# Gates first in stage one, the last expert in fp32 by token tile, retrieval ordered by tile: a fused transformer block on 8 cores

## The chip, the cores and the metric

One Trainium2 chip, 8 cores, each with its own sequence of 256 tokens and width 128; all weights are on every core and the cores exchange nothing. The time is the device time of the slowest core in microseconds (us). In a profile a core has a span, from its first to its last instruction, and each core's clock starts with its own first instruction.

## The reference

For one sequence x (256 x 128), with LN a layer norm without weights:

```python
def ffn(x):                      # "stage": attention, then 8 gated experts
    q, k, v = x @ Wq + bq, x @ Wk + bk, x @ Wv + bv
    a = softmax(q @ k.T * 128**-0.5) @ v @ Wo + bo
    x = x + a                                            # z in the kernel
    gates = softmax(x @ Wg + bg)                         # 256 x 8
    hmid = relu(einsum('sh,ehd->sed', x, W1) + b1)       # "up": 8 x (128 -> 512)
    eout = einsum('sed,edh->seh', hmid, W2) + b2         # "down": 8 x (512 -> 128)
    return x + einsum('se,seh->sh', gates, eout)

def retrieve(x):                 # causal the other way: only s > t, with a decay
    scores = (x * q_scale) @ (x * k_scale).T
    return (scores * sigmoid(decay_logit) ** max(s - t - 1, 0) * (s > t)) @ x * out_scale

x = x + 0.5 * ffn(LN(x))         # stage one   (k = 0)
x = x + retrieve(LN(x))          # retrieval
x = x + 0.5 * ffn(LN(x))         # stage two   (k = 1)
```

## The kernel before, in words

Five engines run five instruction lists written out by hand; semaphores order them, and each engine works its own list strictly in order. A stage has attention and then 16 "pairs" p = 0 to 15: a pair is two of the four 128-blocks of an expert's 512 hidden units, so expert e has pairs 2e and 2e+1. A pair has an up (128 -> 256 hidden units for 256 tokens, into one of four PSUM banks), a relu on ScalarE (line 544) and a down that adds into the expert's PSUM bank. `LAG = 4`: TensorE issues up(p) and then down(p - 4) (lines 483 to 491).

**Precision.** A matmul in plain fp32 counts as two instructions on TensorE (lines 346, 395). The other way splits each operand in a high part, rounded to fp32r, and a low part, the rest, and does three fp32r matmuls (lines 359, 360, 365 for up; 407, 408, 411 for down). `MODE` says which pair's down is whole (fp32) and which is split. Before: pairs 0 to 3 and 15 of stage one and pair 15 of stage two are whole; in stage one the ups of pairs 0 to 3 are whole too. A split needs hi(p), a cast of the relu's output on ScalarE (551) or VectorE (679), and lo(p), a subtraction on VectorE (686), which also frees the bank. The weights' high parts come from casts on ScalarE (501) placed by `CASTS_AT` behind the relus of given pairs, their low parts from subtractions on GpSimd (851); experts 0 and 1, which stage one does in fp32, get their high parts for stage two by a DMA issued on GpSimd (842), after expert 7's load.

**Gates.** The logits are a matmul behind up(0). VectorE adds the bias, takes the maximum and shifts (691 to 696), ScalarE takes the exponential (555), VectorE sums, inverts and multiplies (701 to 707), TensorE transposes (423, at p = 3), ScalarE copies out (559, behind the relu of pair 2 by `GATES_EVAC_AT`). SyncE then stores the gate rows to DRAM (261), waits for them, issues two loads that broadcast them to all partitions (265), and behind these, on the same queue, the load of expert 7's weights (268) and of the decay shapes (269). Per expert VectorE multiplies the down's result by its gate (716) and adds it (729, 733). In stage one it splits z into high and low (666, 668) and forms the residual facc (672) between the shift and the sum of the gates.

**End of a stage.** The sums are transposed back by matmuls with the identity: facc and the last expert's gated result are added by accumulation in PSUM (430, 438), and for the retrieval a second pair of matmuls with a centring matrix gives centred columns (434, 442, 443). The retrieval then: batch statistics of both token tiles (760, 608), variance and key scale (762, 766), centred rows (753), scores (452), masked and scaled scores (771), products with the centred rows (456), sum onto x with the row scale (774, 782), statistics of the next norm (603, 608, 613), centred rows of tile 1 (619), the inverse root on GpSimd (838), u (621, 507). Stage two's attention starts with the transposes of u (288).

Of the kernel before, what the change touches and what calls it, by code (L numbers as in the profile page):

```python
# [26 lines left out]
LAG = 4  # L27
NU = 4
# [16 lines left out]
GATES_T_AT = (3, 4)  # L45
GATES_EVAC_AT = (2, 2)
# [5 lines left out]
MODE = ((WHOLE,) * WHOLE_UP + (IN_BANK,) * (NPAIR - 1 - WHOLE_UP) + (WHOLE,),  # L52
        (IN_SBUF,) * (NPAIR - 1) + (WHOLE,))
# [7 lines left out]
W_HALF = PAIR * P  # L61
# [8 lines left out]
def macaron(nc, x, experts, attn_weights, params, identity, decay_shapes, out, gate_rows):  # L70
    ctx = ExitStack()
    with ctx:
# [6 lines left out]
        def sem(name):  # L79
# [59 lines left out]
        xc = sb("xc", [P, TL, P])  # L139
        qk_scale = sb("qk_scale", [P, 1])  # L140
# [20 lines left out]
        context_ps = (up_ps[3][:, 0:P], side[0][:, 0:P])  # L161

# [29 lines left out]
        end_sum_done, end_gate_done, fold_ready, x_done = (  # L192
            sem(n) for n in ("end_sum_done", "end_gate_done", "fold_ready", "x_done"))
        centerT_ready, rq_done, rk_done, xs_done = (
            sem(n) for n in ("centerT_ready", "rq_done", "rk_done", "xs_done"))
# [32 lines left out]
        def down_of(k, p):  # L228

            return down_ready, NPAIR * k + p + 1  # L230
# [45 lines left out]
        def _(pe):  # L276
# [104 lines left out]
            def down(k, p):  # L381
                e = p // PPE
                if p % PPE == 0:

                    if e >= 4:
                        pe.wait_ge(sum_done, (NE - 2) * k + e - 3)
                    if e == 3:

                        pe.wait_ge(gT_done, k + 1)
# [36 lines left out]
            def fold(k):  # L426

                for t in (1, 0):
                    pe.wait_ge(end_sum_done, TL * k + TL - t)
                    pe.matmul(fold_ps[t], facc[:, tile(t)], ident, start=True, stop=False)  # L430
                    if k == 0 and t == 1:

                        pe.wait_ge(center_set, 1)
                        pe.matmul(center_ps[1], center[:, :], facc[:, tile(1)], start=True, stop=False)

                for t in (1, 0):
                    pe.wait_ge(end_gate_done, TL * k + TL - t)
                    pe.matmul(fold_ps[t], end_gated[:, tile(t)], ident, start=False, stop=True).then_inc(fold_ready, 1)
                if k == 0:
                    for t in (1, 0):  # L440
                        if t == 0:
                            pe.matmul(center_ps[0], center[:, :], facc[:, tile(0)], start=True, stop=False)
                        pe.matmul(center_ps[t], center[:, :], end_gated[:, tile(t)], start=False, stop=True
                                  ).then_inc(centerT_ready, 1)

            def retrieval():
# [6 lines left out]
                for n, (s, t) in enumerate(RETRIEVED):  # L453
                    pe.wait_ge(pT_done, n + 1)
                    pe.wait_ge(center_done, 1 + TL - s)
# [18 lines left out]
            for k in range(PHASES):  # L474
# [8 lines left out]
                for p in range(NPAIR + LAG):  # L483
                    if p < NPAIR:
                        up(k, p)
                    if k == 0 and p == 0:
                        logits(k)
                    if p == GATES_T_AT[k]:
                        gates_T(k)
                    if p >= LAG:  # L490
                        down(k, p - LAG)
                fold(k)
                if k == 0:
                    retrieval()

        @block.scalar
        def _(act):
            def cast_w_hi(e, n):
                act.wait_ge(w_in[e], 16)
                cols = slice(0, W_HALF if (e, n) == (NE - 1, 1) else HID)  # L500
                act.copy(whi[:, e, n, cols], wraw[:, e, n, cols]).then_inc((w1hi_done, w2hi_done)[n][e], 1)  # L501

            def attention(k):

                act.wait_ge(rstd_done, 2 * k + 1)
                act.wait_ge(center_done, (1, 2 + TL)[k])
                act.activation(u[:, 1, :], xc[:, 1, :], ACT.Copy, scale=rstd[:, 2 * k, 1:2]).then_inc(u1_done, 1)
# [57 lines left out]
            for k in range(PHASES):  # L565
# [19 lines left out]
                if k == 0:  # L585
# [9 lines left out]
                    for t in (1, 0):  # L595
                        act.wait_ge(center_done, 1 + TL - t)
# [3 lines left out]
        def _(dve):  # L600
            def norm_stats(n, t):

                dve.bn_stats(stats[:, n, t, :], xs[:, t, :]).then_inc(stat_done, 1)

            def row_moments(n):
                for i, t in enumerate((1, 0) if n else (0, 1)):
                    dve.wait_ge(stat_done, TL * n + i + 1)
                    last = dve.bn_aggr(mv[:, n, t, :], stats[:, n, t, :])
                last.then_inc(var_done, 1)
                dve.wait_ge(var_done, n + 1)  # L610

            def plus_eps(n):
                dve.tensor_scalar(var_eps[:, n, :], mv[:, n, :, 1], EPS, None, ALU.add).then_inc(eps_done, 1)

            def normalise(n):

                row_moments(n)
                plus_eps(n)
                dve.tensor_scalar(xc[:, 1, :], xs[:, 1, :], mv[:, n, 1, 0:1], None, ALU.subtract).then_inc(center_done, 1)
                dve.wait_ge(rstd_done, n + 1)  # L620
# [89 lines left out]
            def gate(k, e):  # L710

                G = (NE - 1) * k + e
                dve.wait_ge(down_ready, NPAIR * k + PPE * (e + 1))
# [6 lines left out]
            def add(k, e):  # L720
# [4 lines left out]
                if e >= 1:  # L725
                    dve.wait_ge(sum_done, (NE - 2) * k + e)
                if e < NE - 2:
                    so_far = zF if k and e == 0 else facc
                    dve.tensor_tensor(facc[:, :], gated[e % 4], so_far[:, :], ALU.add).then_inc(sum_done, 1)
                else:  # L730

                    for t in (1, 0):
                        dve.tensor_tensor(facc[:, tile(t)], gated[e % 4][:, tile(t)], facc[:, tile(t)], ALU.add
                                          ).then_inc(end_sum_done, 1)

            def finish(k):
                e = NE - 1

                dve.wait_ge(down_ready, NPAIR * (k + 1))
                for t in (1, 0):  # L740
                    dve.scalar_tensor_tensor(out=end_gated[:, tile(t)], in0=down_ps[e % 4][:, tile(t)],
                                             scalar=pcol[:, COL_B2 + e:COL_B2 + e + 1], in1=gbc[:, e, tile(t)],
                                             op0=ALU.add, op1=ALU.mult).then_inc(end_gate_done, 1)
# [8 lines left out]
            def center_rows(t):  # L752
                dve.tensor_scalar(xc[:, t, :], fold_ps[t], mv[:, 1, t, 0:1], 0.5, ALU.subtract, ALU.mult).then_inc(center_done, 1)

            def retrieval():


                for n, t in enumerate((1, 0)):
                    dve.wait_ge(fold_ready, n + 1)
                    dve.bn_stats(stats[:, 1, t, :], fold_ps[t]).then_inc(stat_done, 1)  # L760
                row_moments(1)
                dve.tensor_scalar(var_eps[:, 1, :], mv[:, 1, :, 1], 0.25, EPS, ALU.mult, ALU.add).then_inc(eps_done, 1)
                dve.wait_ge(dmask_done, 1)
                center_rows(1)
                dve.wait_ge(eps_done, 2)
                dve.reciprocal(key_scale[:, :], var_eps[:, 1, :]).then_inc(key_scale_done, 1)
                center_rows(0)
                dve.wait_ge(key_scale_done, 1)
                for n, (s, t) in enumerate(RETRIEVED):
                    dve.wait_ge(rsc_ready, n + 1)  # L770
                    dve.scalar_tensor_tensor(out=pT[:, n, :], in0=rsc_ps[n], scalar=key_scale[:, s:s + 1], in1=dmask[:, n, :],
                                             op0=ALU.mult, op1=ALU.mult).then_inc(pT_done, 1)
                dve.wait_ge(rstd_done, 2)
                dve.tensor_scalar(row_scale[:, :], rstd[:, 1, :], pcol[:, COL_OSCALE:COL_OSCALE + 1], None, ALU.mult
                                  ).then_inc(row_scale_done, 1)

                for n, t in enumerate((1, 0)):
                    dve.wait_ge(r_ready, n + 1)
                    if n == 0:
                        dve.wait_ge(row_scale_done, 1)  # L780
                        dve.wait_ge(xs_done, TL)
                    dve.scalar_tensor_tensor(out=xs[:, t, :], in0=r_ps[t], scalar=row_scale[:, t:t + 1], in1=xs[:, t, :],
                                             op0=ALU.mult, op1=ALU.add).then_inc(rx_done, 1)
                for n, t in enumerate((1, 0)):
                    dve.wait_ge(rx_done, n + 1)
# [137 lines left out]
```

## Time and profile before

| | us |
|---|---|
| median of 3 runs | 84.07 (84.06 to 84.38) |
| the profiled execution | 84.45 |
| its span, slowest core (5) | 82.7 |
| spans of the eight cores | 79.3 to 82.7 |

| engine | busy on core 5 | share |
|---|---|---|
| TensorE, matmul | 75.4 us | 91% |
| VectorE | 55.2 us | 67% |
| ScalarE | 52.7 us | 64% |
| GpSimd | 25.5 us | 31% |

A busy share is an average over stages that are bound by different things: TensorE is at 100% in stage two and waits at a few places elsewhere. A row of a timeline gives the start of an instruction (or of a run of equal ones) in us from the span's start, its duration, engine, line, operation, output and inputs, the count, and in brackets how long the engine was idle before and which instruction ended that. Durations of matmuls contain a modelled tail, so the pitch from start to start is what counts for a stream.

### The profile page before, as it was taken

The page shows a single profiled execution, that of the slowest core. Times are in us where ns is not written, and L with a number is a line of the kernel's source. Part 1 is how long each engine was busy: PE and PEld are TensorE (multiplying, and loading weights), DVE is VectorE, ACT ScalarE, POOL GpSimd, SP SyncE. Part 2 cuts the span into 40 slices and gives each one's busy share as a digit, 9 for nine tenths or more (in the row PEclk, how much of TensorE's full clock was granted, in tenths as well). Part 3 has the DMA queues.
Part 4 walks back from the last instruction along what each step waited for, and adds up shares of the span by engine and source line. Part 5 has one row for each costly group of instructions (what it writes and reads, how often), then busy time and mean ns, then how long its engine had stood idle before and what let it go on. Part 6 is the DMA issues. An engine that isn't in the chain of part 4 may idle for free.

```text
span 82.7 us, 1580 instructions; the slowest of 8 cores (79.3 to 82.7 us)
## 1 busy us (share of the span) xinstructions
PE 75.4 (91%) x549; PEld 71.2 (86%) x549; DVE 55.2 (67%) x148; ACT 52.7 (64%) x131; POOL 25.5 (31%) x30
## 2 busy tenths in 40 slices
PE   4999999906999999999999969999999999999980
PEld 4998979605899999999998949899999999999950
DVE  1446734992088658797979836653858589999960
ACT  2435636964996999999306034714999999998000
POOL 1051003992999619499903120000000000000000
PEclk9999999999579999999999999999999999999999
DMA  1979999820099974910000000000003910000001
GB/s 11 269 180 198 311 319 327 317 81 8 4 61 198 394 298 83 392 48 0 0 0 0 0 0 0 0 8 0 0 4 131 319 65 0 0 0 0 4 0 63
DMA packets 2919, 8.46 MB, mean 102 GB/s; under 512 B 464, under 2 KB 864, under 8 KB 2912
## 3 DMA queue, kind: packets, MB, share of 16 engines
q1 hardware_dynamic: 2336, 7.23, 30.2%
q0 software_dynamic: 288, 1.05, 4.0%
q10 hardware_dynamic: 288, 0.09, 0.4%
q8 instruction: 4, 0.07, 0.3%
q14 instruction: 3, 0.02, 0.1%
HBM read 8.22 MB, written 0.15 MB: 101 GB/s over the span
## 4 chain that ended last, share of the span: by engine, by line
PE 79%; DVE 11%; issue 4%; POOLq 1%; POOL 1%; ACT 1%
PE up_ps L359 9%; PE up_ps L365 8%; PE up_ps L360 8%; PE down_ps L395 8%; PE down_ps L407 8%; PE down_ps L408 7%; PE down_ps L411 7%; PE up_ps L280 7%; PE down_ps L305 2%; DVE facc L672 2%; DVE zlo L668 2%; PE down_ps L318 1%; PE up_ps L346 1%; PE down_ps L326 1%; PE up_ps L326 1%
## 5 line engine op out<-in xcount | busy, mean ns | idle before, releaser
L851 POOL TENSOR_TENSOR wlo<-wraw,whi 128x512 fp32r<-128x512 f32 (+1 forms) x16 | 20.0, 1279 | 9.7 <-ACT whi L501 8.6
L544 ACT ACTIVATE hF<-up_ps,pcol 128x256 f32<-128x256 f32 x42 | 17.1, 469 | 2.8 <-PE up_ps L365 2.8
L359 PE MATMUL up_ps<-zhi,wlo 128*128 128x256 f32 x56 | 17.0, 305 | 0.0
L360 PE MATMUL up_ps<-zhi,whi 128*128 128x256 f32 x56 | 15.9, 285 | 0.0
L365 PE MATMUL up_ps<-zlo,whi 128*128 128x256 f32 x56 | 15.8, 286 | 0.0
L407 PE MATMUL down_ps<-hhi,wlo 128*128 128x256 f32 x52 | 14.7, 283 | 0.0
L408 PE MATMUL down_ps<-hhi,whi 128*128 128x256 f32 x52 | 14.6, 281 | 0.0
L411 PE MATMUL down_ps<-hlo,whi 128*128 128x256 f32 x52 | 14.6, 280 | 0.0
L280 PE MATMUL up_ps<-zeros 128*128 128x256 f32 x59 | 11.3, 336 | 1.2 <-DVE zeros L788 1.2
L686 DVE TENSOR_TENSOR hlo<-hF,hhi 128x512 fp32r<-128x512 f32 x15 | 10.3, 689 | 3.0 <-ACT hhi L551 2.6
L359 PEld LDWEIGHTS up_ps<-zhi,wlo 128*128 128x128 f32 x56 | 10.8, 193 | 0.4
L360 PEld LDWEIGHTS up_ps<-zhi,whi 128*128 128x128 f32 x56 | 10.8, 193 | 0.2
L365 PEld LDWEIGHTS up_ps<-zlo,whi 128*128 128x128 f32 x56 | 10.7, 193 | 0.0
L280 PEld LDWEIGHTS up_ps<-zeros 128*128 128x128 f32 x59 | 9.3, 230 | 1.2 <-DVE zeros L788 1.2
L407 PEld LDWEIGHTS down_ps<-hhi,wlo 128*128 128x128 f32 x52 | 9.8, 188 | 0.0
L408 PEld LDWEIGHTS down_ps<-hhi,whi 128*128 128x128 f32 x52 | 9.8, 188 | 0.0
L411 PEld LDWEIGHTS down_ps<-hlo,whi 128*128 128x128 f32 x52 | 9.8, 188 | 0.0
L686 DVE TENSOR_TENSOR hlo<-up_ps,hhi 128x512 fp32r<-128x512 f32 x11 | 7.6, 688 | 3.1 <-ACT hhi L551 2.2
L544 ACT ACTIVATE up_ps<-up_ps,pcol 128x256 f32<-128x256 f32 x22 | 8.9, 442 | 0.8 <-PE up_ps L365 0.7
L501 ACT CAST whi<-wraw 128x512 fp32r<-128x512 f32 (+1 forms) x12 | 6.9, 594 | 1.5 <-DMA wraw<-experts 1.5
L395 PE MATMUL down_ps<-hF,wraw 128*128 128x256 f32 x24 | 7.2, 432 | 0.0
L551 ACT CAST hhi<-hF 128x512 fp32r<-128x512 f32 x11 | 6.8, 622 | 0.3
(133 smaller groups left out, 117.5 us busy)
## 6 DMA issues: line engine op xcount, KB each, us to landing
wraw<-experts SPq DMA_DIRECT2D x8, 512.0 KB, 10.8
gbc<-gate_rows SPq DMA_DIRECT2D x4, 512.0 KB, 5.5
whi<-experts POOLq DMA_DIRECT2D x2, 512.0 KB, 4.6
shp<-decay_shapes SPq DMA_DIRECT2D x1, 384.0 KB, 8.5
wattn<-attn_weights SPq DMA_DIRECT2D x1, 260.0 KB, 3.0
xs<-x_rows SPq DMA_DIRECT2D x1, 128.0 KB, 2.5
out_rows<-xs SPq DMA_DIRECT2D x1, 128.0 KB, 1.7
ident_t<-identity ACTq DMA_DIRECT2D x1, 64.0 KB, 2.7
```

Source lines behind the costliest of these rows:

```text
L280: pe.matmul(up_ps[2][:, 0:SEQ], zeros[:, 0:P], zeros[:, :], start=True, stop=True)
L359: pe.matmul(dst, w1lo[:, e, tile(d)], zhi[:, :], start=True, stop=False)
L360: pe.matmul(dst, w1hi[:, e, tile(d)], zhi[:, :], start=False, stop=False)
L365: last = pe.matmul(pair_bank(k, p)[:, i * SEQ:(i + 1) * SEQ], w1hi[:, e, tile(d)], zlo[:, :], start=False, stop=True)
L395: last = pe.matmul(dst, wraw[:, e, 1, tile(d)], kept(k, p)[:, i * SEQ:(i + 1) * SEQ], start=(d == 0), stop=(d == DQ - 1))
L407: pe.matmul(dst, w2lo[:, e, tile(d)], hhi[:, slot(k, p), cols], start=(d == 0), stop=False)
L408: pe.matmul(dst, w2hi[:, e, tile(d)], hhi[:, slot(k, p), cols], start=False, stop=False)
L411: last = pe.matmul(dst, w2hi[:, e, tile(d)], hlo[:, slot(k, p), cols], start=False, stop=(d == DQ - 1))
L501: act.copy(whi[:, e, n, cols], wraw[:, e, n, cols]).then_inc((w1hi_done, w2hi_done)[n][e], 1)
L544: act.activation(h, up, ACT.Relu, bias=pcol[:, COL_B1 + n:COL_B1 + n + 1]).then_inc(relu_done, 1)
L686: dve.tensor_tensor(hlo[:, slot(k, p), :], h, hhi[:, slot(k, p), :].bitcast(F32), ALU.subtract).then_inc(lo_done, 1)
L851: pool.tensor_tensor(wlo[:, e, n, cols], wraw[:, e, n, cols], whi[:, e, n, cols].bitcast(F32), ALU.subtract).then_inc((w1lo_done, w2lo_don ...
```

## The change

- Stage one on TensorE: up(0), logits, up(1), then up(2), down(0), up(3), down(1), the transposes of the gates, up(4), down(2), up(5), down(3), up(6), and from there up(p), down(p - 3). Before, up(p), down(p - 4), with the transposes behind up(3).
- VectorE finishes the gates before it splits z and forms the residual. ScalarE copies the transposed gates out behind relu 3 instead of 2; the casts of experts 4 to 7 stand at other pairs, expert 7's first now behind pair 8 and its second is dropped.
- The last expert's down is fp32 for both its pairs in both stages, done by token tile: tile 1's four matmuls of 128 columns, then tile 0's, each into a bank of its own (`end_down`). Pair 14 needs no hi and lo, expert 7's second matrix no cast and no split.
- At the end of stage one VectorE adds the gated result and facc (`total`) and TensorE folds the total in one matmul instead of two. In stage two the fold still adds in PSUM.
- The retrieval goes tile by tile: statistics and key scale of tile 1, statistics of tile 0, first product, key scale of tile 0, and so on; the next norm's statistics of tile 1 stand ahead of tile 0's addition. The centred rows move from VectorE to ScalarE (with half the mean from GpSimd), the row scale from VectorE to GpSimd.

```diff
 LAG = 4
+FIRST_LAG = 3
+WHOLE_LAG = 2
-GATES_T_AT = (3, 4)
-GATES_EVAC_AT = (2, 2)
+GATES_T_AT = 4
+GATES_EVAC_AT = (3, 2)
-MODE = ((WHOLE,) * WHOLE_UP + (IN_BANK,) * (NPAIR - 1 - WHOLE_UP) + (WHOLE,),
-        (IN_SBUF,) * (NPAIR - 1) + (WHOLE,))
+MODE = ((WHOLE,) * WHOLE_UP + (IN_BANK,) * (NPAIR - PPE - WHOLE_UP) + (WHOLE,) * PPE,
+        (IN_SBUF,) * (NPAIR - PPE) + (WHOLE,) * PPE)
-CASTS_AT = {0: ((3, 0),), 1: ((3, 1),), 2: ((4, 0), (4, 1)), 3: ((5, 0),), 4: ((5, 1),),
-            5: ((6, 0),), 6: ((6, 1),), 9: ((7, 0),), 10: ((7, 1),)}
+CASTS_AT = {0: ((3, 0),), 1: ((3, 1),), 2: ((4, 0), (4, 1)), 3: ((5, 0), (5, 1)),
+            5: ((6, 0),), 6: ((6, 1),), 8: ((7, 0),)}
...
+            def end_down(k):
+                e = NE - 1
+                pe.wait_ge(*bank_free(k, NPAIR + 2))
+                pe.wait_ge(sum_done, (NE - 1) * k + e - 3)
                 for t in (1, 0):
+                    for d in range(DQ):
+                        p = e * PPE + d // PAIR
+                        if t == 1 and d % PAIR == 0:
+                            pe.wait_ge(relu_done, PAIR * (NPAIR * k + p + 1))
+                        cols = slice(d % PAIR * SEQ + t * P, d % PAIR * SEQ + (t + 1) * P)
+                        last = pe.matmul(end_ps[t], wraw[:, e, 1, tile(d)], kept(k, p)[:, cols], start=(d == 0), stop=(d == DQ - 1))
+                    last.then_inc(end_ready, 1)
+            def fold_totals():
+                pe.wait_ge(center_set, 1)
+                for n, t in enumerate((1, 0)):
+                    pe.wait_ge(total_done, n + 1)
+                    pe.matmul(center_ps[t], center[:, :], total[:, tile(t)], start=True, stop=True).then_inc(centerT_ready, 1)
+                    pe.matmul(fold_ps[t], total[:, tile(t)], ident, start=True, stop=True).then_inc(fold_ready, 1)
...
+                    up(k, 0)
+                    logits(k)
+                    up(k, 1)
+                    for p in range(WHOLE_LAG, WHOLE_UP + WHOLE_LAG):
+                        if p == GATES_T_AT:
+                            gates_T(k)
                         up(k, p)
+                        down(k, p - WHOLE_LAG)
+                    for p in range(WHOLE_UP + WHOLE_LAG, WHOLE_UP + FIRST_LAG):
+                        up(k, p)
+                    for p in range(WHOLE_UP + FIRST_LAG, NPAIR + FIRST_LAG):
+                        if p < NPAIR:
+                            up(k, p)
+                        if p < NPAIR - PPE + FIRST_LAG:
+                            down(k, p - FIRST_LAG)
+                end_down(k)
...
-                    for t in (1, 0):
-                        act.wait_ge(center_done, 1 + TL - t)
+                    for n, t in enumerate((1, 0)):
+                        act.wait_ge(half_mean_done, n + 1)
+                        act.activation(xc[:, t, :], fold_ps[t], ACT.Identity, bias=half_mean[:, t:t + 1], scale=0.5).then_inc(xc_done, 1)
                         act.activation(xs[:, t, :], fold_ps[t], ACT.Copy, scale=0.5).then_inc(xs_done, 1)
...
             def retrieval():
+                fold_moments(1)
+                key_scaled(1)
                 dve.wait_ge(dmask_done, 1)
+                fold_moments(0)
+                weigh(0)
+                key_scaled(0)
+                weigh(1)
+                weigh(2)
+                add_retrieved(1)
+                center_rows(2)
+                add_retrieved(0)
+                plus_eps(2)
...
                 gate_shift(k)
                 if k == 0:
+                    gate_sum(k)
+                    gate_norm(k)
                     split_z()
                     residual()
...
+            for n, t in enumerate((1, 0)):
+                pool.wait_ge(var_done, TL + n + 1)
+                pool.tensor_scalar(half_mean[:, t:t + 1], mv[:, 1, t, 0:1], -0.5, None, ALU.mult).then_inc(half_mean_done, 1)
+                pool.wait_ge(eps_done, n + 2)
+                pool.tensor_tensor(rstd[:, 1, t:t + 1], var_eps[:, 1, t:t + 1], mhalf[:, 0:1], ALU.pow).then_inc(rstd_done, 1)
+                pool.wait_ge(rstd_done, n + 2)
+                pool.tensor_scalar(row_scale[:, t:t + 1], rstd[:, 1, t:t + 1], pcol[:, COL_OSCALE:COL_OSCALE + 1], None, ALU.mult
+                                   ).then_inc(row_scale_done, 1)
             inverse_std(2)
```

## Rows read from the trace of the kernel before

**Rows 1.** Cores view: span and mean granted TensorE clock of two cores.

```profile
core 2: 80.6 us, clock 1.000
...
core 5: 82.7 us, clock 0.979
```

**Rows 2.** Windows view, core 5: stretch, length, busy time and instructions by engine, clock.

```profile
core 5: us, PE busy (x) PEld busy (x) DVE busy (x) ACT busy (x) POOL busy (x), PEclk, DMA share, GB/s
...
19.27:24.50 5.23, 5.23 (x24) 4.61 (x25) 1.43 (x3) 4.81 (x12) 3.85 (x4) 0.67 0.33 17
```

**Rows 3.** Timeline of core 5 around the gates of stage one.

```profile
13.64 2.84 PE L346 MATMUL up_ps<-zF,wraw 128*128 128x256 f32 x12
13.73 5.46 POOL L851 TENSOR_TENSOR wlo<-wraw,whi 128x512 fp32r<-128x512 f32 x4 [7.13 <-ACT whi L501]
...
14.23 0.80 DVE L696 TENSOR_TENSOR lsh<-lg,nlmx 128x16 f32<-128x16 f32 x1
...
15.27 1.38 DVE L668 TENSOR_TENSOR zlo<-zF,zhi 128x256 fp32r<-128x256 f32 x1
...
18.37 0.84 DVE L707 TENSOR_TENSOR gts<-lex,lrc 128x16 f32<-128x16 f32 x1
...
19.27 0.38 PE L423 MATMUL down_ps<-ident_t,gts 128*8 128x128 f32 x2 [2.79 <-DVE gts L707]
```

**Rows 4.** Waits of TensorE on core 1, then on core 6: us, times, longest.

```profile
PE down_ps L423 <- DVE gts L707: 2.6, 1, 2.6
...
PE down_ps L423 <- DVE gts L707: 1.0, 1, 1.0
```

**Rows 5.** Core 5, end of stage one: timeline of two engines, then the chain.

```profile
36.64 0.69 DVE L686 TENSOR_TENSOR hlo<-up_ps,hhi 128x512 fp32r<-128x512 f32 x1
...
38.11 0.68 DVE L686 TENSOR_TENSOR hlo<-up_ps,hhi 128x512 fp32r<-128x512 f32 x1
...
37.37 0.28 PE L359 MATMUL up_ps<-zhi,wlo 128*128 128x256 f32 x1
...
38.07 0.28 PE L407 MATMUL down_ps<-hhi,wlo 128*128 128x256 f32 x1
...
41.08 0.86 PE down_ps L395 x4
```

**Rows 6.** Timeline of ScalarE on core 5, stage one's first pairs.

```profile
15.70 0.83 ACT L544 ACTIVATE hF<-up_ps,pcol 128x256 f32<-128x256 f32 x2
16.42 0.61 ACT L501 CAST whi<-wraw 128x512 fp32r<-128x512 f32 x1
16.93 0.85 ACT L544 ACTIVATE hF<-up_ps,pcol 128x256 f32<-128x256 f32 x2
...
19.69 0.36 ACT L559 COPY gT<-down_ps 8x256 f32<-8x256 f32 x1 [1.91 <-PE down_ps L423]
```

**Rows 7.** Timeline of core 2: the gates' copy and the load of expert 7.

```profile
18.47 0.36 ACT L559 COPY gT<-down_ps 8x256 f32<-8x256 f32 x1
...
21.03 0.43 SPq L268 DMA_DIRECT2D wraw<-experts  x1
```

**Rows 8.** Line view of expert 7's load (L268): issue to landing, core 4, then 1.

```profile
DMA to landing us min/median/max: 5.8/5.8/5.8
...
DMA to landing us min/median/max: 8.3/8.3/8.3
```

**Rows 9.** Timeline of core 5: issue of that load, and who waited for it.

```profile
22.36 0.43 SPq L268 DMA_DIRECT2D wraw<-experts  x1
...
30.73 1.28 POOL L842 DMA_DIRECT2D whi<-experts  x2 [2.62 <-DMA wraw<-experts]
```

**Rows 10.** Timeline of core 5: end of the retrieval.

```profile
47.28 0.69 POOL L838 TENSOR_TENSOR rstd<-var_eps,mhalf 128x2 f32<-128x2 f32 x1 [2.60 <-DVE var_eps L613]
...
48.01 0.35 DVE L621 TENSOR_SCALAR u<-xs,mv,rstd 128x128 f32<-128x128 f32 x1 [0.62 <-POOL rstd L838]
```

**Rows 11.** Timeline and chain of core 5: end of the kernel.

```profile
78.15 0.86 PE down_ps L395 x4
...
79.98 0.55 DVE L749 SCALAR_TENSOR_TENSOR xs<-down_ps,xs 128x128 f32<-128x128 f32 x2 [0.32 <-PE down_ps L438]
```

More of the change, by code:

```diff
@@ L139, in macaron @@
         xc = sb("xc", [P, TL, P])
+        xcn = sb("xcn", [P, P])
+        half_mean = sb("half_mean", [P, TL])
+        total = sb("total", [P, SEQ])
         qk_scale = sb("qk_scale", [P, 1])
@@ L424, in gates_T @@
                 last.then_inc(gT_ready, 1)
-            def fold(k):
+            def end_down(k):
+                e = NE - 1
+                pe.wait_ge(*bank_free(k, NPAIR + 2))
+                pe.wait_ge(sum_done, (NE - 1) * k + e - 3)
                 for t in (1, 0):
-                    pe.wait_ge(end_sum_done, TL * k + TL - t)
-                    pe.matmul(fold_ps[t], facc[:, tile(t)], ident, start=True, stop=False)
-                    if k == 0 and t == 1:
-                        pe.wait_ge(center_set, 1)
-                        pe.matmul(center_ps[1], center[:, :], facc[:, tile(1)], start=True, stop=False)
-                for t in (1, 0):
-                    pe.wait_ge(end_gate_done, TL * k + TL - t)
-                    pe.matmul(fold_ps[t], end_gated[:, tile(t)], ident, start=False, stop=True).then_inc(fold_ready, 1)
[L439 to L444, printed above, removed]
@@ L725, in add, with finish @@
                 if e >= 1:
[L726 to L736, printed above, removed]
-                e = NE - 1
[L739 to L743, printed above, removed]
+                    dve.wait_ge(sum_done, (NE - 1) * k + e)
+                so_far = zF if k and e == 0 else facc
+                dve.tensor_tensor(facc[:, :], gated[e % 4], so_far[:, :], ALU.add).then_inc(sum_done, 1)
+            def finish(k, t):
+                e = NE - 1
+                turn = TL * k + TL - t
+                dve.wait_ge(end_ready, turn)
+                dve.scalar_tensor_tensor(out=end_gated[:, tile(t)], in0=end_ps[t],
+                                         scalar=pcol[:, COL_B2 + e:COL_B2 + e + 1], in1=gbc[:, e, tile(t)],
+                                         op0=ALU.add, op1=ALU.mult).then_inc(end_gate_done, 1)
+                if k == 0:
+                    dve.wait_ge(end_gate_done, turn)
+                    dve.wait_ge(sum_done, NE - 1)
+                    dve.tensor_tensor(total[:, tile(t)], end_gated[:, tile(t)], facc[:, tile(t)], ALU.add).then_inc(total_done, 1)
             def last_rows():
@@ L750, in last_rows @@
                                              op0=ALU.mult, op1=ALU.add).then_inc(x_done, 1)
-            def center_rows(t):
-                dve.tensor_scalar(xc[:, t, :], fold_ps[t], mv[:, 1, t, 0:1], 0.5, ALU.subtract, ALU.mult).then_inc(center_done, 1)
-            def retrieval():
[L758 to L762, printed above, removed]
-                dve.wait_ge(dmask_done, 1)
[L764 to L785, printed above, removed]
-                    norm_stats(2, t)
@@ L790, in _ @@
             for t in range(TL):
-                norm_stats(0, t)
+                norm_stats(0, t, xs[:, t, :])
+            for t in range(TL):
+                row_moments(0, t)
+            plus_eps(0)
+            center_rows(0)
             normalise(0)
@@ L827, in _ @@
                 add(k, NE - 2)
-                finish(k)
+                for t in (1, 0):
+                    finish(k, t)
                 if k == 0:
@@ L844, in split_w_lo @@
             def split_w_lo(e):
-                for n in range(2):
-                    cols = slice(0, W_HALF if (e, n) == (NE - 1, 1) else HID)
+                for n in range(1 if e == NE - 1 else 2):
                     if e in DMA_CASTS:
```

111 lines of the change are left out of this document (70 added, 41 removed).

## Prediction

> **What bounds the kernel now.** I read the spans of the cores first: core 5 ends last, at 82.7 us, core 2 at 80.6 [rows 1]. Then the page's slices: TensorE is busy almost everywhere and its granted clock is full except in two slices. The windows view gives that place on core 5: 19.27 to 24.50, mean granted clock 0.67, so partly at 1.2 and partly at 2.4 GHz [rows 2]. The timeline shows what came before: TensorE has issued its last fp32 up matmul by 16.5, then waits 2.79 us for the gates' transpose (line 423), because VectorE does the split of z (zlo) and the residual (facc) before it normalises the gates, which end at 19.21 (18.37 + 0.84) [rows 3]. So stage one holds a stall of 2.8 us and, on cores 5 and 7, some 1.6 us of slow clock after it (two fp32 downs in 1.60 and 1.18 us against 0.86, and pairs at 0.21 us a matmul). Cores 2, 3, 4 and 6 waited only 1.0 to 1.2 us there and kept the clock; core 1 waited 2.6 and kept it too [rows 4]. From the last down matmul of stage one, which ends at 41.94 on core 5 (41.08 + 0.86 [rows 5]), 40.8 us follow to the end of the span, nearly all TensorE's. The question is where 41.94 goes.
>
> **Gates first.** By [rows 3] TensorE is free at about 16.3 (12 instructions at 0.215 from 13.64). In its new order it then has two fp32 downs, of four instructions and 0.86 us each [rows 5], before the transpose: free at 18.0. VectorE: lsh ends at 15.03, the exponential, lsm and lrc end by 15.7, gts takes 0.84 and ends at about 16.6, zhi 0.28, zlo 1.38: done at 18.0 to 18.3. So both waits close at about 18.2 and the first fp32r up starts there instead of at 19.45, with two downs already done. The stall is gone and with it the reason for the slow clock.
>
> While GpSimd works, lsh (128x16) takes 0.80 us and ends at 15.03 and GpSimd's first product, by its four equal shares, at about 15.1; zlo takes 1.38 [rows 3]. The Trainium skill, "SBUF — State Buffer", section "Who interferes with whom", says that VectorE and GpSimd share a port pair under an exclusive lock for the whole instruction; the trace agrees. By it the earlier cast for expert 4, which takes GpSimd's pause at 19.19 away, lets one more VectorE operation wait for up to 1.4 us. By the rows alone zlo is on time; by the rule up(4) could start 1 us later, which matters only if nothing later binds.
>
> Unbound, TensorE would go on so: from 18.2, two more fp32 downs 1.72, twelve split ups (4 to 15) and ten split downs (4 to 13) at 0.70 (37.37 to 38.07, six matmuls [rows 5]) 15.4, and the last expert by tile, eight fp32 matmuls of 128 columns at 0.22 (half of 0.43), 1.76: end 37.1, 4.8 us earlier.
>
> **What is late next.** ScalarE. Its order is fixed: relu, exponential, then casts. From [rows 6] a pair of relus costs 0.72 of its queue (15.70 to 16.42) and a cast 0.51 (16.42 to 16.93). The transposed gates are now copied out after relu 3 and not after relu 2, with the two casts of expert 4 ahead: 16.93 + 0.72 + 2 x 0.51 + 0.72 = 19.39, against 19.69 before. The copy, and thereby the store of the gate rows, their broadcast, and behind these on the same queue the load of expert 7, are only 0.30 us earlier on core 5. On core 2 ScalarE had no pause before the copy: it stood at 18.47, and stands now at 18.47 + 1.02 + 0.73 = 20.22, so 1.75 later, and expert 7's load is issued at 22.78 instead of 21.03 [rows 7].
> The cast of expert 7 now stands behind pair 8 instead of pair 9. ScalarE comes to it at about 26.6 on core 5: from 19.39 copy 0.36, two casts 1.02, relu 4 and 5 at 0.73, cast 0.51, relu 6, cast, relu 7, hi, relu 8, hi at 0.49 to 0.84. The load takes 5.8 us (core 4) to 8.3 (core 1) from issue to landing [rows 8]; the eight cores lie between, and the late starters have the long ones. I take the middle, 7.05, since the cores will now issue within about 1 us of each other, and 0.26 more until a waiting engine sees it (core 5: 22.36 + 8.1 to 30.73 [rows 9]). That gives W = 22.06 + 7.05 + 0.26 = 29.4 on core 5 and 30.1 on core 2. So ScalarE stands for 2.8 us at that cast, with relu 9 behind it in its queue; TensorE can do up(9) to up(12) and the downs to 8, until 29.8, and stands until hi 9.
> From W on: cast 0.53, relus of 9 0.84, hi 9 0.6, so down(9) at W + 2.0, lo 9 ends at W + 2.7. VectorE then needs 1.47 us a pair for lo, gate and add (36.64 to 38.11 [rows 5]): lo 13 ends at W + 8.6. ScalarE alone would end relu 15 at W + 9.35. Down 13 ends at W + 9.2, the eight fp32 matmuls at W + 10.95. End of stage one: 40.3 on core 5, 41.05 on core 2. The slowest is now of core 2's kind: 41.94 - 41.05 = 0.9 us gained.
>
> **Last expert in fp32.** In each stage 6 split matmuls (0.70) and 0.86 of fp32 become 1.76 by tile: +0.20 on TensorE; in stage one it lies inside the sum above, in stage two it counts in full. What goes: one hi, one lo per stage, a cast and a GpSimd split. VectorE's gate of tile 1 now lies beside tile 0's matmuls. At the end of the kernel before, 79.01 to 79.98 to the last rows' start and 0.55 for both [rows 11]; after: four fold matmuls behind end_down (0.88), 0.2 latency, 0.35: 1.43 against 1.52. Net +0.1. Bounds: 0 to +0.3.
>
> **Retrieval by tile.** Before: 41.94 to u at 48.01, 6.07 us, VectorE nearly without pause [rows 10]. After, counted from the end of end_down: gate and sum of tile 0 0.7, tile 1's fold by 0.45 and stats at 0.66; stats and moments of both tiles, two small operations and three products, interleaved, to 3.1; two additions, each with its stats and moments at about 0.35 + 0.04 + 0.28 + 0.04 + 0.17, and the centred rows between them, to 5.3; GpSimd's power 0.69 [rows 10]; u at 6.1. VectorE loses two centrings and the row scale, and gains two sums, two small operations and the waits of dependent steps. I take 0; by the rows, each of five dependent steps can hide (0.3 gained each at most when it was queued) or cost 0.04 to 0.2, so -0.6 to +0.6. The rows centred on ScalarE end by 3.0, before the product needs them at 3.2; GpSimd's small operations have no row but the power (0.7), so half_mean costs 0.1 to 0.7: at 0.7 the second tile is 0.5 late.
>
> **Sum.** -0.9 + 0.1 + 0 = -0.8 against the profiled execution, 84.45 us (span 82.7 and 1.75 around it). The median shown is 84.07, so 83.3.
>
> **Rivals.** (A) Forecast: expert 7 in the middle of its range, 83.3, own range 82.4 to 84.0. (B) The load comes in time (fewer bytes in flight at once, or the copy earlier than I count) and TensorE is unbound: core 2 starts 0.4 later than core 5, end 37.6, -4.2: 79.9; halfway 81.5. For it: TensorE's stall is certain to go. Against: even with 5.8 us W is 28.1 on core 5, 1.5 behind ScalarE's arrival. (C) The load takes 8.1 to 8.3 as on the late cores: W 31.2, end 42.1 on core 2, +0.3: 84.3. (D) The other side: the wait moved from the gates to hi 9 is long enough to lower the clock. TensorE then stands from 30.2 to 33.2 on core 2, 3.0 us, and 2.79 was enough on core 5 [rows 2, 3]. It decides from some 2.6 us of stall; its price is up to the 1.6 us seen, less the slack of 1.2 between TensorE and VectorE in that stretch, plus C's 0.3 and a late retrieval of 0.5: 85.2.
> The Trainium skill, "TensorE: Matmul & The Clock Gate", section "The HAM clock gate", says that the array goes back to the lower of two levels when it has been idle; by it D would be the rule wherever the new stall is as long as the old one. The trace agrees on cores 5 and 7 and not on core 1 (2.6 us, clock 1.0).
>
> **Chances.** A 0.46, B 0.14, C 0.18, D 0.22. What a measurement can tell from no change is about 0.5%, 0.4 us. Faster: A without its edge and B, 0.57. Same: C's larger part and A's edge, 0.20. Slower: D and a little of C, 0.23. Range: 81.3 to 85.2.
>
> **What would show it.** The wait at the gates' transpose under 0.3 us on every core; two fp32 downs before it; first split up at about 18.2. A wait of ScalarE for expert 7's load at its last cast of about 3 us, and TensorE waiting for ScalarE's hi at pair 9 for 1.5 to 2 us. If that wait is missing, the step "what is late next" is wrong and B holds. If the clock dips at 30 to 36 it is D. End of stage one to u 6.1 us; if it is under 5.5 or over 6.7, my count of the retrieval is wrong.

## The result, and the profile after

The changed kernel takes 85.87 us (median of 4, 85.73 to 86.11), the kernel before 84.06 beside it. The ratio is 1.021 (95% interval 1.017 to 1.025): 1.8 us slower, where 83.3 was forecast, and outside the range of 81.3 to 85.2. In the second of the three sets of experiments below, cores 0 to 3 ran at a granted clock of 0.93 to 0.95 in nearly every execution, the kernel before included, so from that set only the slowest of cores 4 to 7 is compared.

The page of the changed kernel, core 3: the second section, in 40 slices of 2.1 us each.

```profile
span 84.1 us, 1591 instructions; the slowest of 8 cores (80.8 to 84.1 us)
...
PE   4989999999999991899999949999999999999980
...
PEclk9999999999999999659999999999999999999999
```

The slow clock of [rows 2] is still there, but some 14 us later: slices 16 and 17 are 33.6 to 37.8. The idle time ahead of it has moved as well. Waits of core 3: us in total, times, longest.

```profile
DVE hlo L716 <- ACT hhi L581: 6.5, 8, 3.4
...
POOL whi L885 <- DMA wraw<-experts: 4.1, 1, 4.1
ACT whi L531 <- DMA wraw<-experts: 3.4, 1, 3.4
...
PE down_ps L415 <- ACT hhi L581: 1.7, 1, 1.7
```

TensorE waits at the gates' transposes (now line 431) on no core any more; the 2.8 us of [rows 3] are gone. What is new are the third and fourth row (GpSimd waited for the same load before too, 2.6 us on core 5 [rows 9]): ScalarE stands 3.4 us at its cast of expert 7's weights, where before no core stood there longer than 0.64, and TensorE 1.7 us for the high part of pair 9, which stands behind that cast in ScalarE's queue. The timeline of core 3, ScalarE and then TensorE:

```profile
27.58 0.59 ACT L581 CAST hhi<-up_ps 128x512 fp32r<-128x512 f32 x1
31.61 0.62 ACT L531 CAST whi<-wraw 128x512 fp32r<-128x512 f32 x1 [3.44 <-DMA wraw<-experts]
32.13 0.80 ACT L574 ACTIVATE up_ps<-up_ps,pcol 128x256 f32<-128x256 f32 x2
32.97 0.58 ACT L581 CAST hhi<-up_ps 128x512 fp32r<-128x512 f32 x1
...
33.61 0.39 PE L415 MATMUL down_ps<-hhi,wlo 128*128 128x256 f32 x1 [1.68 <-ACT hhi L581]
```

And why the load is so late, from its issue backwards, on the same core:

```profile
14.18 1.13 PE L354 MATMUL up_ps<-zF,wraw 128*128 128x128 f32 x8
...
20.93 0.34 ACT L589 COPY gT<-down_ps 8x256 f32<-8x256 f32 x1
...
21.30 0.34 SPq L269 DMA_DIRECT2D gate_rows<-gT  x1
...
22.71 0.82 SPq L273 DMA_DIRECT2D gbc<-gate_rows  x2
23.57 0.43 SPq L276 DMA_DIRECT2D wraw<-experts  x1
```

The copy starts 6.75 us after up(0); the load is issued 2.6 us later and takes 8.0 us. The chain that ended last runs through all of it:

```profile
23.57 8.01 DMA wraw<-experts
31.61 0.62 ACT whi L531
32.23 0.72 ACT up_ps L574 x2
32.97 0.59 ACT hhi L581
33.59 0.70 DVE hlo L716
34.33 0.49 PE down_ps L419
34.83 0.21 PE down_ps L415
...
38.01 0.12 PE up_ps L367
...
42.45 0.91 PE up_ps L444 x8
```

After the wait the pitch of a split matmul is 0.21 us until 38.0, then 0.12. The windows view of the same core says which of the two levels of the clock these are: mostly 1.2 GHz (a granted clock of 0.62 on average), then 2.4.

```profile
core 3: us, PE busy (x) PEld busy (x) DVE busy (x) ACT busy (x) POOL busy (x), PEclk, DMA share, GB/s
33.50:38.00 4.50, 4.17 (x20) 3.97 (x21) 4.04 (x9) 4.40 (x12) 2.98 (x3) 0.62 0.74 240
38.00:43.40 5.40, 5.40 (x48) 5.27 (x47) 4.77 (x12) 2.93 (x8) 3.99 (x4) 1.00 0.00 0
```

Stage one's last matmul ends at 43.36, against 41.94 on the slowest core before.

Core 7 had the same waits, 3.5 us of ScalarE and 1.7 us of TensorE, and kept its clock. The cores view of both, then core 7's timeline, and last core 3's last matmuls of stage one:

```profile
core 3: 84.1 us, clock 0.980
...
core 7: 83.4 us, clock 1.000
...
30.65 0.62 ACT L531 CAST whi<-wraw 128x512 fp32r<-128x512 f32 x1 [3.47 <-DMA wraw<-experts]
...
34.45 0.69 DVE L716 TENSOR_TENSOR hlo<-up_ps,hhi 128x512 fp32r<-128x512 f32 x1 [0.26 <-PE down_ps L419]
...
41.03 1.06 PE L444 MATMUL up_ps<-hF,wraw 128*128 128x128 f32 x8
...
41.62 0.93 DVE L771 TENSOR_TENSOR total<-end_gated,facc 128x128 f32<-128x128 f32 x1
...
42.29 1.06 PE L444 MATMUL up_ps<-hF,wraw 128*128 128x128 f32 x8
```

From the start of expert 7's cast to the end of stage one core 7 took 11.44 us (30.65 to 42.09), core 3 11.74. All six cores with the full clock took 11.42 to 11.46, and the two with the slow clock, 3 and 4, 11.74 and 11.73. So the slow clock cost 0.3 us of the stage, no more; the rest of the loss is there without it.

### The profile page after: what moved, and what is told of

It is laid out like the page before. It is cut to its first block, busy times and chain, and to the rows that moved or that the text cites. A ratio compares the mean times of both kernels' runs of the same rounds, so it can differ in the third digit from the quotient of the medians.

```text
span 84.1 us, 1591 instructions; the slowest of 8 cores (80.8 to 84.1 us)
## 1 busy us (share of the span) xinstructions
PE 76.6 (91%) x553; PEld 72.6 (86%) x553; DVE 54.5 (65%) x145; ACT 51.7 (61%) x130; POOL 26.2 (31%) x34
## 4 chain that ended last, share of the span: by engine, by line
PE 56%; DMA 16%; ACT 9%; DVE 7%; issue 4%; POOL 3%; SPq 1%; POOLq 1%
DMA wraw<-experts 10%; PE down_ps L419 6%; PE up_ps L367 6%; PE down_ps L415 6%; PE up_ps L373 6%; PE up_ps L368 6%; PE down_ps L416 5%; DMA wattn<-attn_weights 5%; ACT whi L531 3%; PE down_ps L313 3%; ACT hF L574 3%; PE up_ps L444 2%; PE down_ps L444 2%; PE up_ps L288 2%; DMA gate_rows<-gT 2%
## 5 line engine op out<-in xcount | busy, mean ns | idle before, releaser
L893 POOL TENSOR_TENSOR wlo<-wraw,whi 128x512 fp32r<-128x512 f32 x15 | 19.3, 1316 | 9.3 <-ACT whi L531 7.8
L574 ACT ACTIVATE hF<-up_ps,pcol 128x256 f32<-128x256 f32 x44 | 18.0, 471 | 4.2 <-PE up_ps L373 3.3
L367 PE MATMUL up_ps<-zhi,wlo 128*128 128x256 f32 x56 | 16.5, 296 | 0.0
L415 PE MATMUL down_ps<-hhi,wlo 128*128 128x256 f32 x48 | 14.1, 295 | 1.7 <-ACT hhi L581 1.7
L416 PE MATMUL down_ps<-hhi,whi 128*128 128x256 f32 x48 | 13.8, 288 | 0.0
L716 DVE TENSOR_TENSOR hlo<-hF,hhi 128x512 fp32r<-128x512 f32 x14 | 9.7, 689 | 3.0 <-ACT hhi L581 2.6
L716 DVE TENSOR_TENSOR hlo<-up_ps,hhi 128x512 fp32r<-128x512 f32 x10 | 6.8, 687 | 4.3 <-ACT hhi L581 3.9
L531 ACT CAST whi<-wraw 128x512 fp32r<-128x512 f32 x11 | 6.5, 617 | 3.4 <-DMA wraw<-experts 3.4
L574 ACT ACTIVATE up_ps<-up_ps,pcol 128x256 f32<-128x256 f32 x20 | 8.0, 442 | 0.0
L746 DVE SCALAR_TENSOR_TENSOR down_ps<-down_ps,pcol,gbc 128x256 f32<-128x256 f32 x14 | 6.8, 486 | 0.8 <-DMA gbc<-gate_rows 0.3
L581 ACT CAST hhi<-hF 128x512 fp32r<-128x512 f32 x10 | 6.2, 621 | 0.3
```

What stands on the lines that cost most here:

```text
L367: pe.matmul(dst, w1lo[:, e, tile(d)], zhi[:, :], start=True, stop=False)
L415: pe.matmul(dst, w2lo[:, e, tile(d)], hhi[:, slot(k, p), cols], start=(d == 0), stop=False)
L416: pe.matmul(dst, w2hi[:, e, tile(d)], hhi[:, slot(k, p), cols], start=False, stop=False)
L531: act.copy(whi[:, e, n, :], wraw[:, e, n, :]).then_inc((w1hi_done, w2hi_done)[n][e], 1)
L574: act.activation(h, up, ACT.Relu, bias=pcol[:, COL_B1 + n:COL_B1 + n + 1]).then_inc(relu_done, 1)
L716: dve.tensor_tensor(hlo[:, slot(k, p), :], h, hhi[:, slot(k, p), :].bitcast(F32), ALU.subtract).then_inc(lo_done, 1)
```

## The experiments

All ratios are to the kernel before on the same chip in the same set, with 95% intervals. The kernel before took 84.66 us in the first set, 86.83 in the second and 84.25 in the third. Three of the four kernels of the second set were timed again in the third.

**Expert 7's cast two pairs later.**

```diff
-            5: ((6, 0),), 6: ((6, 1),), 8: ((7, 0),)}
+            5: ((6, 0),), 6: ((6, 1),), 10: ((7, 0),)}
```

> The changed kernel with one number different: ScalarE's cast of expert 7's weights stands behind pair 10 instead of pair 8. Theory 1 (the cast of expert 7 waits for a load that lands 10 us after the gates are copied out, and holds back the relus behind it): ScalarE now does pairs 9 and 10 first, so its wait for the load falls from 3.4 us to under 1.2, TensorE's wait for hi 9 (1.7 us) goes, the clock no longer dips, and the time falls by about 2 us to 83.6 to 84.2. Theory 2 (the tighter lag of three pairs or the last expert by tile with the retrieval by tile is what costs): the time stays at 85.5 or more.

83.8 us, ratio 0.992 (0.987 to 0.996): one number turns the loss into a gain. Its waits, core 1:

```profile
ACT whi L531 <- DMA wraw<-experts: 0.9, 1, 0.9
```

ScalarE waits 0.9 us for expert 7's load on this core instead of 3.4 (on the others nothing to 1.4), the wait of TensorE for pair 9's high part is gone on all eight, and their clock is 0.997 or more. Theory 2, that lag, last expert or retrieval carry the loss, falls here: all three are unchanged in this kernel.

**Expert 7's load first.**

```diff
-LOADS_FIRST = 7
+LOADS_FIRST = 8
```

> The changed kernel with expert 7's load issued with the other seven at the start instead of behind the gate rows. Theory 1: no wait at the cast of expert 7 at all, the last expert's matmuls start about 3.5 us earlier than in the changed kernel, time 82.0 to 82.6. The next wait is then VectorE's for the broadcast gates at pair 8 (0.3 us in the changed kernel), up to 0.5 us. Theory 2: 85 or more.

82.81 us, ratio 0.978 (0.970 to 0.987). The time is theory 1's to within 0.2 us. ScalarE waits for expert 7's load on no core (what is left are waits of up to 2.8 us for the first weights, ahead of stage one's relus), and all eight cores keep a clock of 0.998 or more in the profiled execution. The wait for the broadcast gates, expected to be next, is in no core's list; on core 6, the slowest, the exposed waits of TensorE behind stage one are 1.2 us for u and 0.5 for the totals.

**Stage one's order put back, the rest kept.**

```diff
-GATES_T_AT = 4
-GATES_EVAC_AT = (3, 2)
+GATES_T_AT = (3, 4)
+GATES_EVAC_AT = (2, 2)
...
-CASTS_AT = {0: ((3, 0),), 1: ((3, 1),), 2: ((4, 0), (4, 1)), 3: ((5, 0), (5, 1)),
-            5: ((6, 0),), 6: ((6, 1),), 8: ((7, 0),)}
+CASTS_AT = {0: ((3, 0),), 1: ((3, 1),), 2: ((4, 0), (4, 1)), 3: ((5, 0),), 4: ((5, 1),),
+            5: ((6, 0),), 6: ((6, 1),), 9: ((7, 0),)}
...
+                for p in range(NPAIR + LAG):
+                    if p < NPAIR:
                         up(k, p)
...
+                    if p == GATES_T_AT[k]:
+                        gates_T(k)
+                    if LAG <= p < NPAIR - PPE + LAG:
+                        down(k, p - LAG)
...
```

> The changed kernel with stage one's order put back (up(p), down(p - 4), gates behind the residual, copied out behind relu 2, casts as before, expert 7's behind pair 9); the last expert by tile in fp32 and the retrieval by tile stay. My count of those two parts was +0.1 and 0: 84.0 to 84.4. Theory 2 (these parts cost the 1.8 us): 85.3 to 86.

84.93 us, ratio 1.003 (0.999 to 1.006). The time itself lies above the 84.0 to 84.4 that I expected, as does the kernel before in this set; against that kernel the last expert in fp32 and the retrieval by tile together cost 0.2 us, at most 0.5, and may cost nothing. The old stall is back, on core 4:

```profile
PE down_ps L431 <- DVE gts L723: 2.3, 1, 2.3
```

**Stage one's order alone**, on the kernel before: the complement.

```diff
+FIRST_LAG = 3
+WHOLE_LAG = 2
...
-GATES_T_AT = (3, 4)
-GATES_EVAC_AT = (2, 2)
+GATES_T_AT = 4
+GATES_EVAC_AT = (3, 2)
...
-CASTS_AT = {0: ((3, 0),), 1: ((3, 1),), 2: ((4, 0), (4, 1)), 3: ((5, 0),), 4: ((5, 1),),
-            5: ((6, 0),), 6: ((6, 1),), 9: ((7, 0),), 10: ((7, 1),)}
+CASTS_AT = {0: ((3, 0),), 1: ((3, 1),), 2: ((4, 0), (4, 1)), 3: ((5, 0), (5, 1)),
+            5: ((6, 0),), 6: ((6, 1),), 8: ((7, 0),), 9: ((7, 1),)}
...
```

> The kernel before with the new order of stage one alone: gates ahead of the residual, two fp32 downs ahead of the transposes, lag three, copy behind relu 3, expert 7's cast behind pair 8 (its second behind 9); last expert and retrieval as before. Theory 1 (order alone makes expert 7's load late for ScalarE): slower than before by 1.2 to 2 us, about the whole of the change. Theory 2 (last expert by tile and retrieval by tile make the loss): within 0.5 us of before.

> The order of stage one alone on the kernel before, timed again. In the first timing one die was throttled for every kernel; on the other die its slowest core was 0.8 us above that of the kernel before. Theory 1: slower than before by 1.2 to 2 us. Theory 2 (last expert and retrieval by tile make the loss): within 0.5 us.

First timing (second set): 86.99 us in all; the slowest of cores 4 to 7 was at 82.7 to 84.6 us (median 83.4) against 82.1 to 84.2 (82.6). Second timing (third set): 85.56 us, ratio 1.016 (1.002 to 1.030). So the order alone makes a loss of 1.3 us, most of the 1.8 as far as an interval of 0.2 to 2.5 can tell, and its waits on core 3 are those of the changed kernel:

```profile
ACT whi L516 <- DMA wraw<-experts: 3.5, 1, 3.5
...
PE down_ps L409 <- ACT hhi L566: 1.8, 1, 1.8
```

**The gates' copy earlier**, the changed kernel otherwise.

```diff
-GATES_EVAC_AT = (3, 2)
+GATES_EVAC_AT = (2, 2)
```

> The changed kernel with ScalarE's copy of the transposed gates behind relu 2 again, ahead of the two casts of expert 4. Theory 1, step by step: the copy comes when the transposes are done, about 1.2 us earlier than behind relu 3; the gate rows, their broadcast and expert 7's load follow 1.2 us earlier, ScalarE's wait for the load falls from 3.4 to about 2.2 us and the time by 1 to 1.5 us, to 84.4 to 84.9. If the load's landing is set by the DMA traffic and not by the copy, the time stays at 85.9.

84.82 us, ratio 1.009 (1.004 to 1.014): 1.2 points less than the changed kernel. Core 5, timeline and waits:

```profile
18.89 0.36 ACT L589 COPY gT<-down_ps 8x256 f32<-8x256 f32 x1 [0.44 <-PE down_ps L431]
...
ACT whi L531 <- DMA wraw<-experts: 2.7, 2, 2.1
```

The copy now starts 6.15 us after up(0) (12.74), on all eight cores, instead of 6.75 on core 3 and 6.95 on average. It has a wait of its own for the transposes, so it gained a little over half of the 1.2 us that I expected. The load follows it: issued 8.8 us after up(0) instead of 9.5 and landed at 16.5 instead of 17.1, means of the eight cores. The longest wait for the load went from 3.8 us (core 4) to 2.2, in part because ScalarE, held up by its own wait at the copy, comes to the cast 15.1 us after up(0) instead of 14.0 to 14.8. TensorE's wait behind it is 0.7 us at most, and the clock stays at 0.999 or more in the profiled execution. The dependency is the one that the theory names, from the copy to the cast: here too stage one ends 11.42 to 11.46 us after the cast's start on every core.

**The kernel before with the load first**, in two forms.

The first has `LOADS_FIRST = 8` alone, the second also GpSimd's old order, as in the last diff below.

> The kernel before with expert 7's load issued at the start. The stall at the gates and the slow clock after it stay, and behind it the load was no more than 0.4 us late for ScalarE, so theory 1 expects 83.7 to 84.1. If it gains over 1 us, the late load bound the kernel before as well, and the change only made it longer.

> The kernel before with expert 7's load at the start and GpSimd's order kept. In the run that had the load first on the kernel before (87.5), GpSimd's cast loads stood behind expert 7's split, and the decay mask was done 2.2 us after VectorE wanted it. With the order kept that wait goes: theory 1 expects 83.6 to 84.4, as before, because the stall at the gates is untouched. If it stays over 86, it is the load's place among the first eight that hurts.

The first took 87.5 us against 84.66, a clear miss, with means of the clock of 0.956 to 0.960 on three cores, so only the wait is read from it. Timeline of core 2, VectorE and GpSimd:

```profile
45.45 0.35 DVE L753 TENSOR_SCALAR xc<-down_ps,mv 128x128 f32<-128x128 f32 x1 [2.17 <-POOL dmask L873]
...
44.44 0.98 POOL L873 TENSOR_TENSOR dmask<-dpow,shp 128x384 f32<-128x384 f32 x1
```

The number that moves the load also moves expert 7's split on GpSimd ahead of its two cast loads, so the decay mask, last in that queue, was late for the retrieval. The same edit also puts the load among the first eight, and this run does not part the two. With GpSimd's order kept (second set) the median was 86.76 against 86.83, and the slowest of cores 4 to 7 was at 82.3 to 82.9 us against 82.1 to 84.2. That is three executions; a fourth took 245 us, with TensorE busy all along and each matmul several times as long, and its cause is open. It is also the only one of this kernel with a trace. So as far as this set can tell, an early load alone brings the kernel before nothing. That fits the trace of the kernel before, where ScalarE waited for expert 7's load on two cores only, 0.64 us on core 1 and 0.42 on core 2.

**The better versions.** The new order with the load first, casts behind pair 10 (and 11) and GpSimd's order kept, first without and then with the last expert and retrieval by tile. The diff is that of the second, against the changed kernel.

```diff
-            5: ((6, 0),), 6: ((6, 1),), 8: ((7, 0),)}
+            5: ((6, 0),), 6: ((6, 1),), 10: ((7, 0),)}
...
-LOADS_FIRST = 7
+LOADS_FIRST = 8
...
-            for e in range(len(DMA_CASTS), LOADS_FIRST):
+            for e in range(len(DMA_CASTS), NE - 1):
                 split_w_lo(e)
...
-            for e in range(LOADS_FIRST, NE):
-                split_w_lo(e)
+            split_w_lo(NE - 1)
```

> The new order of stage one alone (as b4) with expert 7's load at the start, its casts behind pairs 10 and 11 and GpSimd's order kept; last expert and retrieval as before. Theory 1: faster than before by 1.5 to 2.2 us, 82.0 to 82.8. Against b2 it prices the last expert and the retrieval by tile in a stage without the wait: I expect b2 slower by 0 to 0.5 us.

> The order of stage one alone with expert 7's load at the start and its casts behind pairs 10 and 11, timed again. On the undisturbed die it was 2.4 us under the kernel before: 81.9 to 82.6 here.

> The changed kernel with expert 7's load at the start, its cast behind pair 10, and GpSimd's order kept as in the changed kernel (the cast loads of experts 0 and 1 ahead of expert 7's split, which the earlier run with the load first had behind it). Theory 1: as that run (82.8) or 0 to 0.5 us less, since neither ScalarE nor GpSimd waits: 82.3 to 82.8. Theory 2: no change against the changed kernel's 85.9.

> The whole change with expert 7's load at the start and its cast behind pair 10, timed again. On the undisturbed die 2.2 us under the kernel before: 82.0 to 82.8 here. The difference to the run above is the price of the last expert and the retrieval by tile: 0 to +0.5.

In the second set they took 84.68 and 84.43 us in all, and the slowest of cores 4 to 7 was at 79.5 to 80.9 and 79.4 to 80.9 us against 82.1 to 84.2 (medians 79.8 and 80.1 against 82.6, so 2.8 and 2.5 us and not the 2.4 and 2.2 of the expectations). Timed again: 82.50 us, ratio 0.980 (0.969 to 0.990), and 82.44 us, 0.980 (0.971 to 0.990). Both beat both kernels. Between the two no difference shows, with intervals of up to 0.9 us to either side, so where stage one has no such wait nothing says that the last expert and the retrieval by tile are worth anything either way. The cores view of the second shows what is left: seven cores within 1.1 us (78.1 to 79.2), and core 6, which began up(0) at 14.39 and the others at 11.79 to 12.69.

```profile
core 5: 78.8 us, clock 1.000
core 6: 80.6 us, clock 1.000
core 7: 78.7 us, clock 1.000
```

## Why the prediction was wrong, step by step

The step that failed is the sum from expert 7's load to the end of stage one, 41.05 us on the slowest core where 43.36 was measured. The load was put at the middle of its range (7.3 us with the time to see it, measured 8.0), its issue at core 2's start, the work behind it at 10.95 us (measured 11.44 on the cores with the full clock), and the slow clock at nothing in the forecast's own case (measured 0.3). The path itself was the right one.

**Gates first: right.** Up(0) to the first split up was forecast at 5.9 us (12.3 to 18.2); core 3 shows 5.9 (14.18 to 20.04), with no wait at the transposes. VectorE's gts takes 0.17 us there and not 0.84, with GpSimd between two products; zlo took its 1.38 and was in time. What the prediction's account of the old stall left out is why it was 2.6 to 2.8 us on cores 1, 5 and 7 and at most 1.2 on the other five, with the same order. Core 2's split of z before:

```profile
16.08 0.42 DVE L668 TENSOR_TENSOR zlo<-zF,zhi 128x256 fp32r<-128x256 f32 x1
```

On the three cores the split and the residual ran beside GpSimd's subtractions and took 1.38 and 1.48 us, on the five 0.42 each. The order put them ahead of the gates; their length made the stall.

**The price of the shared port: not decisive.** By the Trainium skill, "SBUF — State Buffer", section "Who interferes with whom", VectorE and GpSimd share a port pair under an exclusive lock. The trace agrees with it in the lengths above, but the extra microsecond that the prediction derived from it showed only as a wait of TensorE of 0.3 us for zlo on core 1, and as none on core 3.

**What is late next: the mechanism right, the sum too small.** The prediction named ScalarE's cast, the load behind the gate rows, and the wait for hi 9, and they are what the trace shows. ScalarE was forecast to come to the cast 14.3 us after up(0), and came after 14.0. The sum from there was for core 2, end of stage one at 41.05; core 3 had 43.36. The 2.3 us between are four terms.

- Core 3 began up(0) at 14.18, not at core 2's 12.70, and the load is issued at 23.57 instead of 22.78: 0.8 us. Two misses partly cancel here: the start is 1.5 us later, and the copy came 6.75 us after it where the forecast for core 2 had 7.5. I had taken the start of each core as it was in one profile. Before, a late start cost little: core 0 started at 14.12, waited only 0.4 us at the gates and ended stage one at 39.9. Now the copy comes 6.5 to 7.6 us after up(0) on every core, and everything follows the copy.
- The load took 8.0 us and was forecast at 7.05 and 0.26: 0.7 us. The reason given for the middle of the range, that the cores would issue within about 1 us, did not come: the issues lie at 21.7 to 23.6 us on the cores' own clocks, as far apart as before (20.3 to 22.4). The loads took 6.5 to 8.4 us, four of eight 7.8 or more, and before it was four of eight too. The kernel's time is the slowest core's, so the right term was the upper end.
- From the landing to the end of stage one every core needed about 11.44 us instead of 10.95, whatever its clock: 0.5 us. VectorE's lo 10 started 1.82 us behind lo 9 and not 1.47, since it waited for TensorE's down 9 (the row at 34.45 on core 7: 0.26 us idle), and the eight fp32 matmuls took 1.95 us with their tail and not 1.76.
- The slow clock added 0.3 us on cores 3 and 4. On core 3 some seventeen split matmuls ran at 0.21 instead of 0.12, 1.6 us; all but 0.3 of that lay in the shade of VectorE's pace.

So what came is close to C, the late load, together with D's sign, a dip of the clock, at 33.5 to 38 us where the prediction named 30 to 36. D's price of 85.2 was 0.7 short: its 0.4 for the clock was near the 0.3 measured, but it lacked the later issue and the longer work behind the landing. Its half microsecond for a late retrieval came on core 7 only, where `total` ran beside the decay mask on GpSimd and took 0.93 us (0.29 on core 3) and u came 6.66 us after stage one and not 6.15. D's condition was wrong as well: I had the clock fall at some 2.6 us of stall, and forecast 3.0 from core 2's early start together with a late load; TensorE stood 1.7 us on four cores, and the clock fell on two of them. By the Trainium skill, "TensorE: Matmul & The Clock Gate", section "The HAM clock gate", idle time brings the lower level. The trace agrees on cores 3 and 4; cores 0 and 7 waited 1.7 us at the same place and show a clock of 1.000. What tells them apart isn't shown by any run here.

**The fast cores pay too.** The prediction did say that on core 2 the load would be issued 1.75 us later than before. That should have carried more weight: moving two casts and a relu ahead of the copy is a loss on each core that had not been stalled, and before these were five of eight, with waits of 1.2 us or less.

**Last expert and end of the kernel: right.** Forecast from the first fold matmul to the last row of the sum onto x: 1.43 us; measured on core 3 1.43 (80.50 to 81.93). From u to the end of the span 34.6 us, against 34.7 before.

**Retrieval: right in the sum.** End of stage one to u: 6.15 us (43.36 to 49.51) on core 3, 6.16 to 6.23 on six others, against a forecast of 6.1 and 6.07 before. The terms:

```profile
44.64 0.23 POOL L918 TENSOR_SCALAR half_mean<-mv 128x1 f32<-128x1 f32 x1 [2.65 <-DVE mv L639]
44.85 0.58 POOL L920 TENSOR_TENSOR rstd<-var_eps,mhalf 128x1 f32<-128x1 f32 x1
...
47.57 0.34 DVE L804 SCALAR_TENSOR_TENSOR xs<-up_ps,row_scale,xs 128x128 f32<-128x128 f32 x1
...
48.49 0.17 DVE L647 TENSOR_SCALAR var_eps<-mv 128x2 f32<-128x2 f32 x1
...
49.51 0.34 DVE L651 TENSOR_SCALAR u<-xs,mv,rstd 128x128 f32<-128x128 f32 x1 [0.84 <-POOL rstd L881]
```

GpSimd's half mean costs 0.23 us, near the lower end of 0.1 to 0.7; VectorE is busy from 44.03 to 48.66 almost without pause, as it was before [rows 10]. The stretch is bound by the count of VectorE's steps, and the change trades steps for steps.

**What holds the cause.** That the wait for expert 7's load makes the loss is shown: it goes with the cast moved (-2.5 us), with the load moved (-3.6), and shrinks with the copy moved (-1.0), while the other parts stay; the order alone brings it (+1.3). These are differences of the ratios, since the sets ran on different chips. The span of core 3 is the sum of its start (14.18), the landing (17.43 later), the work of stage one behind it (11.74), the retrieval (6.15) and the rest (34.6), and of these the slow clock holds 0.3; without it the profiled execution would still be 1.1 of its 1.4 us behind the kernel before. That split is read from one execution.

## What to carry to other kernels

When a stall goes, walk each in-order queue behind it and ask which load its next instruction waits for, and what that load's own issue waits for: here a load for the end of the stage stood on a queue behind a result from its middle, and two casts ahead of a copy delayed it. For a kernel whose time is the slowest of eight cores, put the upper end of a transfer's spread into the sum and the latest start, not the middle of either. When a wait and a slow clock come together, look for a core that had the wait and kept the clock: it prices the two apart, and here the clock was the small part. And before rejecting a change that lost, look at where one instruction stands: this one lost 1.8 us with a cast behind pair 8, won 0.7 with it behind pair 10 and about 1.7 to 1.8 with the load at the start.

## What the runs showed of the hardware that was not expected

- A 512 KB load of the same form, issued at the same point of the program by eight cores, took 6.5 to 8.4 us from issue to landing, behind two broadcasts on its queue; before, 5.8 to 8.3.
- A wait of TensorE of 1.7 us lowered the clock on two cores (means of 0.980 and 0.979 over the span) and left it at 1.000 on two others; before, 2.6 us left it and 2.8 lowered it twice. The dip cost the stage 0.3 us; the rest of the slower matmuls' 1.6 lay behind VectorE's work.
- A 128x16 product on VectorE took 0.17 us between GpSimd's subtractions and 0.84 beside them [rows 3], a 128x256 subtraction 0.42 and 1.38, a 128x128 addition 0.29 and 0.93.
